# Mode weights split inside the first image's load stage, with four tiles there and loads three steps ahead

### What is the reference?

```python
x = x + wavelet_mix(_gn(x), w_approx, w_detail, dense_kernel, dense_bias)
x = x + fourier_mix(_gn(x), weights_real, weights_imag)
x = x + nearest_code(_gn(x), codebook)
x = x + conv3x3(_gn(x), kernel, bias)

def fourier_mix(x, weights_real, weights_imag):
    x_ft = jnp.fft.rfft2(jnp.transpose(x, (0, 3, 1, 2)), norm='ortho')
    Wc = weights_real + 1j * weights_imag                 # (64, 64, 16, 16)
    out_modes = jnp.einsum('bixy,ioxy->boxy', x_ft[:, :, :16, :16], Wc)
    ...                                                   # zero elsewhere, irfft2
```

### What was edited?

The constants' staging places move to the end of `SCR`, so that they no longer overlap a tile. The eight rounds of load, split and store ahead of the stage are gone from SyncE, ScalarE and VectorE and stand inside the first image's stage, one round for every four steps, with one buffer for the piece and one for its halves. The first image has four tiles in place of two, two of them in `R1`. Images 1 to 7 run as before.

```diff
-        T = [SCR[:, 1408 * u:1408 * (u + 1)].rearrange("p (j r c) -> p j r c", j=2, c=C) for u in range(2)]
+        T = [at.rearrange("p (j r c) -> p j r c", j=2, c=C)
+             for at in (SCR[:, 0:1408], SCR[:, 1408:2816], R1[:, 2048:3456], R1[:, 6144:7552])]
...
-        c32 = SCR[:, 512:768].rearrange("p (k c) -> p k c", c=C)
-        cv32 = SCR[:, 1024:1792].rearrange("p (k n) -> p k n", n=P)
+        c32 = SCR[:, 6656:6912].rearrange("p (k c) -> p k c", c=C)
+        cv32 = SCR[:, 6912:7680].rearrange("p (k n) -> p k n", n=P)
...
+        def slot(a, s):
+            return s % 4 if isinstance(a, int) else s % 2
...
 @block.sync
-            sp.wait_ge(s_const, 16 * len(CONSTS))
-            sp.wait_ge(s_prep, 10)
-            for j in range(8):
-                u = j % 2
-                if j >= 2:
-                    sp.wait_ge(s_wl, j - 1)
-                sp.dma_start(WM[u], modes[:, 32 * j:32 * j + 32, :]).then_inc(s_wm[u], 16)
-                if j:
-                    sp.wait_ge(s_wl, j)
-                    sp.dma_start(halves[j - 1], W16[1 - u].rearrange("p n s o -> p (n s o)")).then_inc(s_ws[1 - u], 16)
...
             def load(a, s):
-                u = s % 2
-                if s >= 2:
-                    sp.wait_ge(s_tp, a * 64 + 2 * s - 2)
+                u = slot(a, s)
+                back = s - (4 if isinstance(a, int) else 2)
+                if back >= 0:
+                    sp.wait_ge(s_tp, a * 64 + 2 * back + 2)
                     past(sp)
-                    sp.wait_ge(s_s1, a * HALVES + s - 1)
+                    sp.wait_ge(s_s1, a * HALVES + back + 1)
                     past(sp)
...
             def halves_of(a, b):
+                lead = 1 if b is not None else 3
                 if a is not None:
-                    load(a, 0)
-                    load(a, 1)
+                    for s in range(lead + 1):
+                        load(a, s)
                 for h in range(AHEAD):
                     if b is not None and 1 <= h <= HALVES:
                         store(b, h - 1)
-                    if a is not None and 2 <= h + 1 < HALVES:
-                        load(a, h + 1)
+                    if a is not None and h and h + lead < HALVES:
+                        load(a, h + lead)
+                    if b is None and h % 4 == 0 and h < HALVES:
+                        sp.dma_start(WM, modes[:, 8 * h:8 * h + 32, :]).then_inc(s_wm, 16)
+                    if b is None and h % 4 == 3 and h < HALVES:
+                        sp.wait_ge(s_wl, h // 4 + 1)
+                        sp.dma_start(halves[h // 4], W16.rearrange("p n s o -> p (n s o)")).then_inc(s_ws, 16)
                     if a is not None and h % 2 and h >= 5:
                         band_store(a, (h - 5) // 2)
...
 @block.scalar
-            for j in range(8):
...
+            def mode_high(j):
+                act.wait_ge(s_wm, 16 * (j + 1))
+                if j:
+                    act.wait_ge(s_ws, 16 * j)
                     past(act)
-                act.activation(W16[u][:, :, 0, :], WM[u], ACT.Copy, scale=WSCALE).then_inc(s_wh, 1)
+                act.activation(W16[:, :, 0, :], WM, ACT.Copy, scale=WSCALE).then_inc(s_wh, 1)
...
                     if a is not None and 0 <= h - 1 < HALVES:
                         block_copy(a, b, h - 1, 0)
+                    if b is None and h % 4 == 2 and h < HALVES:
+                        mode_high(h // 4)
...
 @block.vector
-            for j in range(8):
...
+            def mode_low(j):
                 dve.wait_ge(s_wh, j + 1)
-                dve.scalar_tensor_tensor(W16[u][:, :, 1, :], WM[u], WSCALE, W16[u][:, :, 0, :],
-                                         ALU.mult, ALU.subtract).then_inc(s_wl, 1)
+                dve.scalar_tensor_tensor(W16[:, :, 1, :], WM, WSCALE, W16[:, :, 0, :], ALU.mult, ALU.subtract).then_inc(s_wl, 1)
...
                     if a is not None and 0 <= h - 1 < HALVES:
                         low_rows(a, h - 1)
+                    if b is None and h % 4 == 2 and h < HALVES:
+                        mode_low(h // 4)
```

More of the change, by code:

```diff
@@ L136, in fused_layers @@
         idy = SCR[:, 1280:1408]
-        WM = [R1[:, 2048 * u:2048 * (u + 1)].rearrange("p (n o) -> p n o", o=C) for u in range(2)]
-        W16 = [R1[:, 4096 + 2048 * u:6144 + 2048 * u].bitcast(F16).rearrange(
-            "p (n s o) -> p n s o", s=2, o=C) for u in range(2)]
+        WM = R1[:, 0:2048].rearrange("p (n o) -> p n o", o=C)
+        W16 = R1[:, 4096:6144].bitcast(F16).rearrange("p (n s o) -> p n s o", s=2, o=C)
         WB = [(R1[:, 2048 * i:2048 * (i + 1)] if i < 4 else SCR[:, 2048 * (i - 4):2048 * (i - 3)]).bitcast(F16).rearrange(
@@ L174, in fused_layers @@
         s_st = sem("statistics_step")
-        s_tile = [sem(f"tile_loaded{u}") for u in range(2)]
+        s_tile = [sem(f"tile_loaded{u}") for u in range(4)]
         s_tp = sem("tile_transposed")
@@ L219, in fused_layers @@
         s_dv = sem("mode_vectors_ready")
-        s_wm = [sem(f"mode_weights_loaded{u}") for u in range(2)]
-        s_ws = [sem(f"mode_halves_stored{u}") for u in range(2)]
+        s_wm = sem("mode_weights_loaded")
+        s_ws = sem("mode_halves_stored")
         s_wld = [sem(f"mode_halves_loaded{i}") for i in range(6)]
@@ L276, in st_base, with tile_count @@
             return (b * 4 + layer) * NST
+        def slot(a, s):
+            return s % 4 if isinstance(a, int) else s % 2
+        def tile_count(a, s):
+            return 96 * (s // 4 + 1) if isinstance(a, int) else 96 * (a * 16 + s // 2 - 7)
         def past(eng):
@@ L367, in halves_of @@
                         past(sp)
+                if b is None:
+                    sp.wait_ge(s_ws, 128)
                 if a is not None:
@@ L419, in block_turn @@
             def block_turn(a, s, m):
-                pe.wait_ge(s_tile[s % 2], 96 * (a * 16 + s // 2 + 1))
+                pe.wait_ge(s_tile[slot(a, s)], tile_count(a, s))
                 if s or m or not isinstance(a, int) or a:
@@ L427, in block_turn @@
                         r = 2 + 2 * (2 * m + kk)
-                        t = pe.transpose(bank(6)[:, (2 * kk + j) * P:(2 * kk + j + 1) * P], T[s % 2][:, j, r:r + 2, :], id32[:])
+                        t = pe.transpose(bank(6)[:, (2 * kk + j) * P:(2 * kk + j + 1) * P], T[slot(a, s)][:, j, r:r + 2, :], id32[:])
                 t.then_inc(s_tp, 1)
@@ L1065, in low_rows @@
                 for j in range(2):
-                    t = dve.scalar_tensor_tensor(tb[u][:, j], T[u][:, j, 2:10:2, :], 3.0, ta[u][:, j], ALU.mult, ALU.add)
+                    t = dve.scalar_tensor_tensor(tb[u][:, j], T[slot(a, s)][:, j, 2:10:2, :], 3.0, ta[u][:, j], ALU.mult, ALU.add)
                 t.then_inc(s_s1, 1)
@@ L1431, in row_sums @@
                 u = s % 2
-                pool.wait_ge(s_tile[u], 96 * (a * 16 + s // 2 + 1))
+                v = slot(a, s)
+                pool.wait_ge(s_tile[v], tile_count(a, s))
                 if s >= 2:
@@ L1435, in row_sums @@
                 past(pool)
-                pool.tensor_tensor(ta[u], T[u][:, :, 1:8:2, :], T[u][:, :, 3:10:2, :], ALU.add)
-                pool.tensor_tensor(tb[u], T[u][:, :, 0:7:2, :], T[u][:, :, 4:11:2, :], ALU.add).then_inc(s_padd, 1)
+                pool.tensor_tensor(ta[u], T[v][:, :, 1:8:2, :], T[v][:, :, 3:10:2, :], ALU.add)
+                pool.tensor_tensor(tb[u], T[v][:, :, 0:7:2, :], T[v][:, :, 4:11:2, :], ALU.add).then_inc(s_padd, 1)
             def carry(a, c):
```

### What did one profiled run look like?

One profiled execution on the slowest core, in us unless ns is written; L12 is line 12 of the kernel. 1 busy time (PEld: TensorE's weight loads), 2 busy tenths in 40 slices (PEclk: granted clock), 3 DMA queues, 4 the chain that ended last, 5 costly groups with the idle time before them and its releaser, 6 DMA issues. The chain is left out here.

```text
span 8623.2 us, 211553 instructions
## 1 busy us (share of the span) xinstructions
PE 7776.6 (90%) x65872; PEld 4094.3 (47%) x65872; DVE 6929.5 (80%) x15691; ACT 5597.9 (65%) x9384; POOL 2952.3 (34%) x2708
## 2 busy tenths in 40 slices
PE   3789998899988998889988999899998999988999
PEld 2553355434554345643456334563355633555334
DVE  4679877798777987789767997679976799777984
ACT  2559736597365963769536795368944689345982
POOL 2314333143331433324323243233432234332430
PEclk7889999899998999999998999989999899999999
DMA  6200161001610026000351004410043100530002
GB/s 173 67 31 2 29 156 57 26 2 48 157 42 22 2 66 161 24 18 2 84 142 40 2 2 104 122 40 2 2 121 105 41 2 2 138 93 36 1 4 77
DMA packets 1055302, 483.30 MB, mean 56 GB/s; under 512 B 754816, under 2 KB 1020256, under 8 KB 1044064
## 3 DMA queue, kind: packets, MB, share of 16 engines
q1 hardware_dynamic: 1054304, 470.86, 19.8%
HBM read 295.36 MB, written 175.37 MB: 55 GB/s over the span
## 5 line engine op out<-in xcount | busy, mean ns | idle before, releaser
L725 PE MATMUL PS<-score_hi,R 64*128 64x512 f16 x8192 | 1576.4, 383 | 3.0 <-DVE negsharp L1371 2.8
L986 ACT ACTIVATE SCR<-SCR,negsharp 128x512 fp8e4<-128x512 f32 x2048 | 1330.2, 711 | 0.0
L1371 DVE CUSTOM_DVE_ANT_0 R<-PS,SCR 128x512 f32<-128x512 f32 x2048 | 1323.9, 686 | 7.3 <-PE PS L725 6.2
L986 ACT ACTIVATE SCR<-R,negsharp 128x512 fp8e4<-128x512 f32 x2048 | 1329.3, 711 | 0.1
L1371 DVE CUSTOM_DVE_ANT_0 SCR<-PS,SCR 128x512 f32<-128x512 f32 x2048 | 1324.4, 685 | 3.8 <-PE PS L725 3.2
L1503 POOL TENSOR_TENSOR R<-X,tiny 128x1024 f16<-128x1024 f32 x240 | 454.6, 1894 | 2168.2 <-PE PS L725 2168.2
L852 ACT ACTIVATE R<-PS 128x512 f32<-128x512 f32 x512 | 305.7, 597 | 1224.8 <-PE PS L487 1224.6
L453 PE MATMUL PS<-R,conv_hi 128*128 128x512 f16 x3072 | 1017.2, 385 | 48.4 <-POOL R L1456 48.4
L1051 DVE BATCH_NORM_STATS2 bnst<-X 128x6 f32<-128x512 f32 x1536 | 1001.3, 685 | 45.1 <-ACT X L820 37.6
L755 PE MATMUL PS<-R,code_hi 128*64 128x512 fp8e4 x4096 | 827.2, 400 | 11.6 <-DVE X L1378 11.1
L725 PEld LDWEIGHTS PS<-score_hi,R 64*128 64x128 f16 x8192 | 397.5, 94 | 865.6 <-DVE negsharp L1371 434.2
(11 more groups left out here) (186 smaller groups left out, 16058.4 us busy)
## 6 DMA issues: line engine op xcount, KB each, us to landing
SCR<-x SPq DMA_DIRECT2D x512, 256.0 KB, 3.1
out<-R SPq DMA_DIRECT2D x256, 512.0 KB, 3.2
R<-mode_halves SPq DMA_DIRECT2D x48, 1024.0 KB, 4.8
SCR<-x SPq DMA_DIRECT2D x512, 64.0 KB, 2.7
row_bands<-SCR SPq DMA_DIRECT2D x120, 256.0 KB, 2.5
R<-row_bands SPq DMA_DIRECT2D x48, 512.0 KB, 7.4
SCR<-x SPq DMA_DIRECT2D x512, 32.0 KB, 2.5
SCR<-mode_halves SPq DMA_DIRECT2D x16, 1024.0 KB, 5.9
```

The costliest lines, as they stand in the source:

```text
L725: t = pe.matmul(bank(2 * (k % 3) + q), left[c % 2][rows, pix], table[rows, :], start=i == 0, stop=i == 2)
L986: act.activation(OH[k % 3][t2].bitcast(F8), sharp[(2 * k + t2) % 16], ACT.Exp, bias=negsharp[:, k % 8, t2:t2 + 1], scale=-1.0, saturate=Fa ...
L1371: dve.tensor_tensor_reduce(sharp[(2 * k + t2) % 16], bank(2 * (k % 3) + t2), code_bias, -SHARP, FAR, ALU.add, ALU.min, negsharp[:, k % 8, ...
```

### How long did it take before?

| | |
|---|---|
| time, median of 3 runs | 8625.41 us (8624.9 to 8632.67) |
| profiled execution | 8625.06 us, span 8623.2 us |
| TensorE busy | 7776.6 us (90%) |
| VectorE busy | 6929.5 us (80%) |
| ScalarE busy | 5597.9 us (65%) |
| GpSimd busy | 2952.3 us (34%) |
| read from and written to HBM | 295.36 MB and 175.37 MB |

### Did it help?

New time over old: 0.998, so close to no change.

The changed kernel takes 8611.22 us, the median of 20 runs (8595.94 to 8630.82). The kernel before took 8626.52 us on the same chips (20 runs, 8619.57 to 8645.08). The ratio is 0.998, with a 95% interval of 0.9974 to 0.9986: 15 us faster, between 12 and 22. The profiled execution took 8604.25 us.

The account below looks back on a forecast made before the run. The load stage was taken as paced by a two-step cycle around SyncE's band stores; 62 us gained at the start less 38 given back inside makes 24 us gained, so 8600 us, 8573 to 8624 in 8 of 10 cases.

Parts of the forecast that it names:

- The start gains 62 us: Ahead of the first image's load stage: TensorE waits only for constants and VectorE's preparation (about 16.4 us), starting 62 us sooner.
- The stage is paced by a cycle of band store, band copy, transposes and the load in front of the next store: Load stage: band stores leave 12.7 us apart, a cycle of two steps, which four tiles do not shorten.
- Each group of four steps costs about 5.5 us more, in seven of the eight groups: Load stage with the split inside: added transfers and VectorE's split give back 38 us in all.
- Its three terms, 1.5, 2.5 and 1.3 us: Load stage, per group: 1 MB weights load 1.5, band store landing later behind 1 MB halves 2.5, VectorE's split 1.3 us.
- VectorE's hold: Load stage, every second cycle: VectorE's 2.29 us of split holds the next low rows and load back by 1.3 us.
- The strongest way to the slower side: Load stage: 4.8 us per megabyte plus VectorE's whole 2.29, 12 us in seven groups, 84 against 62; 8647 us.

### Why the gain was right in kind and smaller than forecast

The main cause: the split's move takes 61.0 us off the start and puts 46.7 us into the load stage, mostly (26.8 of the 46.7 us) because its 1 MB transfers stand in SyncE's order in front of the small stores of bands that pace the stage. The kernel became 15 us faster (ratio 0.998, 0.9974 to 0.9986). With the transfers moved behind those stores, and nothing else altered, the stage fell from 255.2 to 228.4 us and the time to 8585.03 us (ratio 0.9949, 0.9932 to 0.9965).

- **The start gains 62 us.** Right: the first transpose came 61.0 us sooner. It waited for VectorE's preparation, which ended 0.9 us later than before.
- **The stage is paced by a cycle of band store, band copy, transposes and the load in front of the next store, so more tiles do not shorten it.** Right. With the four tiles alone, and the split ahead as before, the stage took 204.8 us against 208.5, and band stores left every 12.6 us, as before. With the split inside and two tiles it took 259.2 us against 255.2 with four. The four tiles are worth about 4 us either way.
- **Each group of four steps costs about 5.5 us more, in seven of the eight groups.** Its three terms, 1.5, 2.5 and 1.3 us, add up to 5.3, so 37 us and not 38. Measured from the first band store to the next stage, 179.6 us (107.30 to 286.89) became 218.3 (54.24 to 272.57): 38.7 us. That this meets the 38 is luck, as neither the size nor the count held. The first five groups of four steps behind that store cost 6.0 to 7.6 us each, 34.2 together, and the two at the end 4.6 together: no tile was left to be held behind the last load of weights, the last store of halves left 4.5 us ahead of its band store, and four tiles shorten the end (with the four tiles alone by 2.9 us).
- **The first group was charged nothing. This is the step that failed**: "About 5.5 us in seven of the eight groups". From the first transpose to the first band store it was 29.0 us and became 36.9, 7.9 more. Of these, 3.5 go away when the later loads of weights are left out (first band store then 33.4 us after the first transpose). The rest stood behind the first piece: a tile's issue held for 3.71 us, ScalarE's wait of 3.73 us for the weights, and ScalarE's table load of 1.28 us, which the kernel before had paid ahead of the stage; that these make the rest is argued, not shown.
- **The terms of the 5.5 us.** The load of weights was put at an estimated 1.5 us in each of seven groups, 10.5 us. Leaving seven loads out took off 22.3 us, 3.5 of them in the first group. The load holds SyncE's issue of tile transfers for about 3 us, and the forecast had counted only later landing. The store of the halves ahead of a band store was put at 2.5 us a time, 17.5 us; with the two stores swapped 13.0 us went. It stood right ahead of a band store in six places, not seven; there the band copy started a median of 4.8 us after the band store's issue in place of 2.8, and the issue ahead itself took about half a microsecond. VectorE's hold was put at 1.3 us a time, 9.1 us; with one split in place of eight, on ScalarE and VectorE both, 12.9 us went. Two terms were too small and one too large, so the errors partly cancelled.
- **The strongest way to the slower side**, every megabyte delaying a store by 4.8 us and the split costing all its 2.29 us, did not occur: the four steps in the middle of the stage took 6.7 us more, not 12.
- **The sum.** Forecast were 62 less 38, 24 us; start and stage gave 61.0 less 46.7, 14.3 us.
- **The chances.** The forecast was 8600 us and leaned on a gain of over 0.2% (0.66); the median came out at 0.18%, in the case that had been given 0.25, and the interval of 0.14 to 0.26% holds the line between the two. The range of 8573 to 8624 held the time of 8611.22.

What stays open is why a tile's issue is held. From the load of weights to the next band store the DMA engines' time was full (104.7% of it between 143.3 and 150.4 us), which fits a wait for room, but nothing was run to separate the number of packets from their bytes. In the kernel before, with no 1 MB transfer in the stage, one issue of a tile's part took 1.57 us. How the split's cost divides between ScalarE and VectorE is open too, and it comes from a single run. The 8 us by which the later, unchanged images differed between the two profiles also stay unexplained; single runs of one kernel spread by more.

### What carries over to other kernels?

Work moved from an idle head into a stage with idle engines is paid for in that stage's cycle, not in its busy shares: find the cycle first (here a small store, what waits for it, and the load that the next store stands behind), and put the price of each added transfer on it. On an engine that only issues transfers, try a large one directly behind the small one that others wait for, where the engine would have waited next: here that gave 26.8 us with the same bytes. When a cost per round is counted, count the first and the last rounds by themselves: here the first cost 7.9 us where nothing had been charged, and the last two 4.6 where 11 had been.

### What did the runs show of the hardware that was not expected?

**A DMA issue can be held by what was queued before it.** Issuing the second part of a tile took a median of 0.58 us, and up to 3.4 us in the middle of the stage behind a 1 MB load; with the later loads left out the longest was 1.1 us, and in the kernel before 0.75. The third part, 0.47 us as a rule, took up to 1.6 us in all three kernels, so tiles alone can hold an issue for about a microsecond.

**VectorE and GpSimd slow each other.** With tiles present ahead, GpSimd starts its next row sums while VectorE forms the low rows. VectorE's operation on 128 x 512, the low-row sum at line 1062, took a mean of 684 ns before and 1135 ns after; with the four tiles alone, and the split ahead of the stage, it was 1105 ns. Groups of the changed kernel, and one instance in its timeline:

```profile
L1062 DVE SCALAR_TENSOR_TENSOR SCR<-SCR 128x512 f32<-128x512 f32 x32 | 36.3, 1135 | 28.9 <-POOL SCR L1440 28.9
```

```profile
134.26 1.26 POOL L1439 TENSOR_TENSOR SCR<-SCR 128x512 f32<-128x512 f32 x1
134.33 1.73 DVE L1062 SCALAR_TENSOR_TENSOR SCR<-SCR 128x512 f32<-128x512 f32 x1 [2.04 <-POOL SCR L1440]
135.47 1.71 POOL L1440 TENSOR_TENSOR SCR<-SCR 128x512 f32<-128x512 f32 x1
```

VectorE's operation begins 1.19 us before GpSimd's ends, and takes 1.73 us where 0.69 is usual: about the two added up (1.88). GpSimd's next one takes 1.71 in place of 1.27. With two tiles and the split inside the mean was 714 ns. The Trainium skill, SBUF — State Buffer, section "SBUF: two separate sides", says of the port pair that the two engines share that it is an exclusive lock, which a VectorE operation with two SBUF inputs also takes against a GpSimd operation that reads SBUF, and that the engine that comes second is blocked for the whole instruction of the other. The rows agree within 0.15 us. It cost nothing in this cycle: the low rows were ready at 137.80 us and their analysis on TensorE began at 139.82, behind the transposes that had waited for the band copy. With the four tiles alone the stage was even 3.7 us shorter.
